# Token slots that carry their own sum, mean, rstd, probability and place: experts that norm, add and scatter to the output in one block

**Profile.** The page is one execution under the profiler, slowest core; times in us unless marked ns, Lnnn a source line. Parts: engine busy times, 40 slices in busy tenths (PEclk is TensorE's granted clock), DMA queues, the critical chain, the costliest instruction groups (busy, mean ns, idle before and its releaser), DMA issues. The chain is left out here.

```text
span 1767.5 us, 29596 instructions
## 1 busy us (share of the span) xinstructions
PE 1199.7 (68%) x8244; PEld 919.8 (52%) x8244; DVE 962.6 (54%) x4652; ACT 416.9 (24%) x1179; POOL 692.5 (39%) x741
## 2 busy tenths in 40 slices
PE   7988976546467878427767716787878682069990
PEld 6856763345367877416667613344544572036660
DVE  5744454888685333263334449199999756301114
ACT  2443223400122222102222203334334210012220
POOL 1210040000766377527767731267777520410005
PEclk9999686556588888658788867767586675579995
DMA  8002001000224556555446544000000000143314
GB/s 275 7 1 73 1 10 46 0 1 3 77 72 129 151 172 179 165 164 139 131 139 190 180 140 134 1 2 2 2 2 2 2 1 0 42 140 105 100 33 119
DMA packets 119475, 138.45 MB, mean 78 GB/s; under 512 B 19204, under 2 KB 99972, under 8 KB 119332
## 3 DMA queue, kind: packets, MB, share of 16 engines
q1 hardware_dynamic: 98324, 93.53, 18.0%
q0 software_dynamic: 18976, 40.20, 7.5%
q10 hardware_dynamic: 2032, 2.98, 0.5%
HBM read 105.34 MB, written 31.31 MB: 77 GB/s over the span
## 5 line engine op out<-in xcount | busy, mean ns | idle before, releaser
L1389 POOL DMA_INDIRECT ring<-xn_rows,source x98 | 103.2, 1053 | 234.1 <-DVE source L1262 180.9
L1428 PE MATMUL bank<-tail,ring 128*96 x900 | 162.1, 318 | 45.7 <-issue 41.7
L1462 DVE COPY arena<-bank 96x256 f32 x225 | 94.7, 421 | 154.1 <-PE bank L1428 135.6
L1428 PE MATMUL bank<-arena,ring 96*128 x900 | 147.0, 315 | 33.6 <-issue 30.5
L1428 PEld LDWEIGHTS bank<-tail,ring 128*96 128x96 f32 x900 | 130.3, 195 | 52.7 <-issue 49.3
L1428 PEld LDWEIGHTS bank<-arena,ring 96*128 96x128 f32 x900 | 136.8, 228 | 37.5 <-issue 37.2
L1462 DVE COPY tail<-bank 128x128 f32 x225 | 65.7, 292 | 118.8 <-PE bank L1428 109.8
L1876 DVE MAX8 tail<-tail 128x8 f32<-128x49 f32 x900 | 106.8, 195 | 41.5 <-ACT tail L1938 41.4
L1409 PE MATMUL bank<-ident,ring 128*96 128x128 f32 (+1 forms) x294 | 76.0, 332 | 77.8 <-DMA ring<-hidden_rows,source 61.8
L1389 POOL DMA_INDIRECT ring<-hidden_rows,source x98 | 92.5, 944 | 69.5 <-DMA hidden_rows<-arena 39.9
L1397 POOL DMA_INDIRECT fk_parts<-ring,target x98 | 95.0, 969 | 48.3 <-ACT ring L1481 30.9
(11 more groups left out here) (285 smaller groups left out, 2550.4 us busy)
## 6 DMA issues: line engine op xcount, KB each, us to landing
ring<-L_ffn_f_know SPq DMA_DIRECT2D x225, 96.0 KB
ring<-L_ffn_r_know SPq DMA_DIRECT2D x225, 96.0 KB
ring<-rk_parts SPq DMA_DIRECT2D x24, 384.0 KB, 3.7
arena<-L_ffn_w SPq DMA_DIRECT2D x16, 576.0 KB, 4.3
arena<-x SPq DMA_DIRECT2D x4, 1920.0 KB, 19.5
moe_in<-zeros SPq DMA_DIRECT2D x1, 3072.0 KB, 12.1
arena<-moe_in SPq DMA_DIRECT2D x8, 384.0 KB, 4.7
moe_out<-arena POOLq DMA_DIRECT2D x8, 384.0 KB, 5.2
```

The source lines that it names most:

```text
L1389: pool.indirect_dma_start(out=self.x[:, t % X_RING, :], out_offset=None, in_=self.rows, in_offset=bass.IndirectOffsetOnAxis(ap=self.m.sour ...
L1428: mm = pe.matmul(m.bank[2 + s % 4][0:self.op, o * WINDOW:(o + 1) * WINDOW], self.w[:, s % W_RING, h, o * self.op:(o + 1) * self.op], self. ...
L1462: dve.tensor_copy(self.product_of[:, :, bass.ds(begins[s % LOADS], WINDOW)], m.bank[2 + s % 4][0:self.op, 0:self.oh * WINDOW].rearrange("q ...
```

**Old kernel.**

| | before |
|---|---|
| median of 3 runs | 1763.36 us |
| lowest, highest | 1757.46, 1774.83 us |
| the profiled execution's own time | 1769.18 us |
| its span in the profile | 1767.5 us |
| PE busy | 1199.7 us (68%) |
| DVE busy | 962.6 us (54%) |
| POOL busy | 692.5 us (39%) |
| ACT busy | 416.9 us (24%) |
| routing's last VectorE instruction starts at | 1520.01 us |
| first row of an expert on PE | 1560.43 us |
| the last expert's last bias add starts at | 1723.94 us |

**Task.**

```python
h = h + _L1_attn_ref(_layernorm(h, axis=-1), ...)
h = h + _L1_ffn_ref(_layernorm(h, axis=-1), ...)   # 64 images x 49 tokens = 3136 rows of 192

def _L1_ffn_ref(x, switch_w, switch_b, w1, b1, w2, b2):
    xf = x.reshape(-1, D)                            # N = 3136, E = 8, F = 768
    capacity = int(1.25 * N / E)                     # 490
    probs = softmax(xf @ switch_w + switch_b)
    prob_max, routes = max(probs), argmax(probs)
    # within an expert, tokens are ranked by probability; rank < capacity is kept
    buf[routes, rank] = xf                           # only the kept tokens
    h = gelu(buf @ w1 + b1)
    o = h @ w2 + b2
    y = where(keep, o[routes, rank], xf)
    return y * prob_max
```

**Change tried.** The rows in SBUF become 196 wide: `m.rows` holds `m.h` and, behind it, the mean, the rstd, the largest probability and 3136 minus the token's number. GpSimd fills these four columns during routing. What is scattered to the slots is this row, not the normed one. Every expert then computes the norm of its rows itself on VectorE, with the mean and the rstd in the row, and after the second product multiplies by the probability, adds the row's sum, and has GpSimd scatter the 128 rows of a tile to their places in the output; empty slots (zeros) point behind its end and are dropped by the bounds check. For all tokens, `h + scale_xn * xn` is computed first by VectorE and stored to the output by ScalarE's queue; the scatters of the experts wait for these stores. Scatter, experts and output are now one block, the loops over experts are unrolled, the loads of the first weights are issued ahead of the wait for the scatters, three buffers hold the experts' rows, and the stage `finish` is gone, with `moe_out`.

```diff
+ROW = D + 4
+MEAN, RSTD, PROB, LEFT = range(D, ROW)
...
     sp.dma_start(m.moe_in[0:MOE_SLOTS, :].rearrange("(t q) d -> q t d", q=P),
-                 m.zeros[:, 0:D].unsqueeze(1).broadcast_to([P, MOE_SLOTS // P, D])).then_inc(m.sems["c_fill_moe"], 16)
+                 m.zeros[:, 0:ROW].unsqueeze(1).broadcast_to([P, MOE_SLOTS // P, ROW])).then_inc(m.sems["c_fill_moe"], 16)
...
+            pool.tensor_copy(m.rows[:, :, MEAN], m.mv[:, :, 0])
+            pool.tensor_copy(m.rows[:, :, RSTD], m.rstd[:, :])
+            pool.tensor_scalar(m.rows[:, :, LEFT], m.pair_id[:, :, 0], -0.25, float(TOKENS), ALU.mult, ALU.add)
+            pool.wait_ge(spread, 1)
+            pool.tensor_copy(m.rows[:, :, PROB], m.prob_max[:, :])
...
-            for t in range(TILES):
-                pool.indirect_dma_start(out=m.moe_in, out_offset=bass.IndirectOffsetOnAxis(
-                    ap=m.moe_slot[:, t:t + 1], axis=0), in_=m.xn[:, t, :], in_offset=None).then_inc(sent, 16)
-            pool.wait_ge(sent, 16 * TILES)
...
+            weights(0)
+            weights(1)
             sp.dma_start(r_down, row_to_all(a["L1_ffn_b2"].rearrange("e d -> (e d)"), EXPERTS * D)).then_inc(bias_ready, 16)
+            sp.wait_ge(sent, 16 * TILES)
+            for e in range(3):
+                tokens(e)
+            for e in range(2, EXPERTS):
+                weights(e)
+                if e + 1 < EXPERTS:
+                    tokens(e + 1)
...
-                    pool.dma_start(slots(m.moe_out, 2 * g + u), o[:, u, :, :]).then_inc(stored[u], 16)
+            pool.wait_ge(s["c_fill_moe"], 16)
+            for t in range(TILES):
+                pool.indirect_dma_start(out=m.moe_in, out_offset=bass.IndirectOffsetOnAxis(
+                    ap=m.moe_slot[:, t:t + 1], axis=0), in_=m.rows[:, t, :], in_offset=None).then_inc(sent, 16)
+            pool.wait_ge(based, 16 * (TURNS + 1))
+            for e in range(EXPERTS):
+                for t in range(ST):
+                    pool.wait_ge(o_out, ST * e + t + 1)
+                    pool.indirect_dma_start(out=out, out_offset=bass.IndirectOffsetOnAxis(
+                        ap=m.out_row[:, e, t:t + 1], axis=0), in_=o[:, e % 2, t, :], in_offset=None,
+                        bounds_check=TOKENS - 1, oob_is_err=False).then_inc(stored[e % 2], 16)
...
+            for g in range(TURNS):
+                act.wait_ge(base_ready, GROUP * (g + 1))
+                t0, t1 = g * GROUP, min((g + 1) * GROUP, TILES - 1)
+                act.dma_start(out[t0 * P:t1 * P, :].rearrange("(j q) d -> q j d", q=P), m.xn[:, t0:t1, :]).then_inc(based, 16)
...
+            def base(t):
+                xn_row = m.xn[:, t, :]
+                dve.scalar_tensor_tensor(xn_row, xn_row, m.scale_xn[:, t:t + 1], m.h[:, t, :], ALU.mult, ALU.add)\
+                    .then_inc(base_ready, 1)
+
+            def normalise(e):
+                v = e % 3
+                dve.wait_ge(x_ready[v], 16 * (e // 3) + 16)
+                if e >= 2:
+                    dve.wait_ge(turned, e - 1)
+                dve.tensor_scalar(m.out_row[:, e, :], x[:, v, :, LEFT], -1.0, float(TOKENS), ALU.mult, ALU.add)
+                for t in range(ST):
+                    dve.tensor_scalar(xn[:, e % 2, t, :], x[:, v, t, 0:D], x[:, v, t, MEAN:MEAN + 1],
+                                      x[:, v, t, RSTD:RSTD + 1], ALU.subtract, ALU.mult).then_inc(normed, 1)
...
+                    dve.wait_ge(o_ready, ST * e + t + 1)
+                    dve.tensor_tensor(o[:, u, t, :], m.bank[4 + t][:, 0:D], r_down[:, e * D:(e + 1) * D], ALU.add)\
+                        .then_inc(with_bias, 1)
+                    dve.wait_ge(with_bias, ST * e + t + 1)
+                    dve.scalar_tensor_tensor(o[:, u, t, :], o[:, u, t, :], x[:, v, t, PROB:PROB + 1], x[:, v, t, 0:D],
+                                             ALU.mult, ALU.add).then_inc(o_out, 1)
+
+            for t in range(TILES):
+                base(t)
+            for e in range(2):
+                normalise(e)
+            lift_x(0)
             dve.wait_ge(bias_ready, 16)
+            for e in range(EXPERTS):
+                if e + 1 < EXPERTS:
+                    lift_x(e + 1)
+                if e + 2 < EXPERTS:
+                    normalise(e + 2)
+                rows(e)
...
-        p.stage(scatter_to_experts, m)
-        p.stage(experts, m, a)
-        p.stage(finish, m, out)
+        p.stage(experts, m, a, out)
```

More of the change, by code:

```diff
@@ L77, in __init__ @@
             ("feat_gathered", X_RING), ("feat_sent", O_RING), ("rest_gathered", X_RING), ("rest_sent", O_RING),
-            ("moe_sent", 1), ("ex_stored", 2), ("fin_gathered", GROUP))}
+            ("moe_sent", 1), ("ex_stored", 2))}
     def sb(self, name, shape, dt=F32):
@@ L2097, in _ @@
             mm.then_inc(back_turned, 1)
+        @block.gpsimd
+        def _(pool):
+            pool.tensor_copy(m.rows[:, :, MEAN], m.mv[:, :, 0])
[3 more added lines that the diff above has]
+            pool.tensor_copy(m.rows[:, :, PROB], m.prob_max[:, :])
         @block.scalar
@@ L2183, in _ @@
             then(dve.tensor_scalar(route, value, 0.0, None, ALU.is_equal))
-            then(dve.tensor_tensor(low, value, route, ALU.add))
-            then(dve.tensor_scalar(m.moe_row[:, :], low, -1.0, None, ALU.add))
             then(dve.tensor_tensor(low, route, m.own_row[:, :], ALU.mult))
@@ L2189, in _, with experts @@
             then(dve.tensor_scalar(m.moe_slot[:, :], value, -1.0, None, ALU.add))
[L2191 to L2202, removed]
-            for t in range(TILES):
-                pool.indirect_dma_start(out=m.moe_in, out_offset=bass.IndirectOffsetOnAxis(
-                    ap=m.moe_slot[:, t:t + 1], axis=0), in_=m.xn[:, t, :], in_offset=None).then_inc(sent, 16)
-            pool.wait_ge(sent, 16 * TILES)
-def experts(nc, p, m, a):
-    s = m.sems
[L2213 to L2217, removed]
+            dve.tensor_tensor(m.scale_xn[:, :], m.prob_max[:, :], route, ALU.mult)
+def experts(nc, p, m, a, out):
+    sent, stored, based = p.software["moe_sent"][0], p.software["ex_stored"], m.sems["out_stored"]
+    s = m.sems
+    x_ready, w_ready = [[p.sem(f"ex_{n}{u}") for u in range(k)] for n, k in (("x_ready", 3), ("w_ready", 2))]
+    bias_ready, base_ready = p.sem("ex_bias_ready"), p.sem("ex_base_ready")
+    normed, turned, xt_out, h_ready, h_out, o_ready, with_bias, o_out = [p.sem("ex_" + n) for n in (
+        "normed", "turned", "xt_out", "h_ready", "h_out", "o_ready", "with_bias", "o_out")]
     at = [0]
@@ L2226, in experts @@
     FC = HIDDEN // P
-    x = area(P, 2 * ST * D).rearrange("q (u t d) -> q u t d", u=2, t=ST)
+    x = area(P, 3 * ST * ROW).rearrange("q (u t d) -> q u t d", u=3, t=ST)
+    xn = area(P, 2 * ST * D).rearrange("q (u t d) -> q u t d", u=2, t=ST)
     xt = area(DH, 2 * 2 * EXPERT_SLOTS).rearrange("q (u h n) -> q u h n", u=2, h=2)
@@ L2233, in experts @@
     r_down = area(P, EXPERTS * D)
[L2234 to L2239, removed]
+    w1_dram = a["L1_ffn_w1"].rearrange("e (h q) n -> e q h n", h=2)
+    w2_dram = a["L1_ffn_w2"].rearrange("e (f q) n -> e q f n", q=P)
     with nc.Block() as block:
@@ L2244, in _ @@
         def _(sp):
[L2245 to L2255, removed]
@@ L2257, in _, with weights @@
-            for e in range(2):
-                load(e, e, None)
-            sp.dma_start(r_down, row_to_all(a["L1_ffn_b2"].rearrange("e d -> (e d)"), EXPERTS * D)).then_inc(bias_ready, 16)
-            with sp.Fori(0, EXPERTS // 2 - 1) as g:
-                for u in range(2):
-                    load(2 * g + (2 + u), u, 2 * g + u)
+            def weights(e):
+                u = e % 2
+                if e >= 2:
+                    sp.wait_ge(h_ready, (e - 1) * FC)
+                sp.dma_start(w1[:, u, :, :], w1_dram[e]).then_inc(w_ready[u], 16)
+                if e >= 2:
+                    sp.wait_ge(o_ready, (e - 1) * ST)
+                sp.dma_start(w2[:, u, :, :], w2_dram[e]).then_inc(w_ready[u], 16)
@@ new lines, in tokens @@
+            def tokens(e):
+                if e >= 3:
+                    sp.wait_ge(o_out, (e - 2) * ST)
+                sp.dma_start(x[:, e % 3, :, :], m.moe_in[e * EXPERT_SLOTS:(e + 1) * EXPERT_SLOTS, :]
+                             .rearrange("(t q) d -> q t d", q=P)).then_inc(x_ready[e % 3], 16)
+            weights(0)
+            weights(1)
+            sp.dma_start(r_down, row_to_all(a["L1_ffn_b2"].rearrange("e d -> (e d)"), EXPERTS * D)).then_inc(bias_ready, 16)
+            sp.wait_ge(sent, 16 * TILES)
@@ L2264, in _ @@
+            for e in range(3):
[4 more added lines that the diff above has]
+                    tokens(e + 1)
         @block.gpsimd
         def _(pool):
-            with pool.Fori(0, EXPERTS // 2) as g:
-                for u in range(2):
-                    pool.wait_ge(o_out, ST * (2 * g + u + 1))
-                    pool.dma_start(slots(m.moe_out, 2 * g + u), o[:, u, :, :]).then_inc(stored[u], 16)
+            pool.wait_ge(s["c_fill_moe"], 16)
```

(106 more changed lines are left out.)

**Effect.** Faster: a run takes 1.5% less time than it did.

The changed kernel took 1733.79 us (median of 4 runs, 1723.72 to 1738.41), the kernel before, run beside it, 1765.99 us. The ratio is 0.9847, with a 95% interval of 0.98 to 0.9893: some 27 us faster, between 19 and 35; the two medians themselves lie 32.2 us apart. Forecast were 1721 us and a gain of 42.

What follows compares the result with a forecast made beforehand. GpSimd's scatters, TensorE's experts and a tail of gathers, adds and stores were taken to run one after another. Gains of 38 + 1.5 + 2, about 42 us off the median, gave 1721 us, range 1705 to 1736.

Steps and rivals of the forecast that it cites:

- The main cause: Behind the last product: gathers, adds and stores go, as each 128-row tile is added and scattered on leaving TensorE; some 38 us.
- the tail: From last bias add to end of span: 43.6 us before, about 5 us after, so some 38 us removed.
- the way from routing to the first product: Before the first product: rows load sooner and weights are ready, but VectorE's norms take most back; 1 to 2 us gained.
- the loop over experts: Experts' loop, unrolled: no table load (1.28 us) after the first, against three before, partly hidden; 2 us gained.
- What is added lies off the path: 25 adds and stores run under the scatters, VectorE's norms under products; four scatters (about 5 us) fit an expert's 19 to 20.
- The end: Behind the last product: bias add 0.36 us, a similar VectorE instruction, issue 1 us, landing 2.3 us, semaphores; about 5 us.
- The table loads: In the experts' loop: three loads of 1.28 us, partly hidden, go with unrolling; 2 us gained.
- The rival: Bounds-checked scatters at 6.5 us each on GpSimd outlast the products, ending at about 1785 us; chance of over 1% slower 0.02.

**Why the gain was smaller than predicted.**

**The main cause was right.** The change is faster because the tail behind the last expert is gone: the store of the experts' results, a block boundary, 25 gathers that GpSimd issues 1.25 us apart, and the last stores. From the last bias add to the end the kernel took 43.6 us before and 9.0 us after, 34.6 us less, where the whole stretch from the write of the slots to the end became 33.9 us shorter; the other differences nearly cancel. With the merged block, the early weights, three buffers and the unrolled loops, but with the old tail, the kernel took 0.9959 of the time before (0.9924 to 0.9994), and that stretch came to 243.2 us, against 247.9 before and 214.1 with the whole change.

**The size was 8 us too large: 42 forecast, 33.9 in that stretch (27 us, 19 to 35, in the timed runs).** From the 1763.36 us on which the forecast stood, the measured ratio gives 1736 us, the upper end of the range of 1705 to 1736. Against the terms of the sum, the tail gave 34.6 us for 38, the way from routing to the first product lost 3.6 where 1.5 were to be gained, and the loop over experts gave 2.8 for 2. Two steps failed.

**"What is added lies off the path" was wrong for the 25 adds of `h + scale_xn * xn`: 5.9 us.** They were put under the scatters, since VectorE is idle there. But the scatters are issued by GpSimd, one behind the other, and bound the stretch; and GpSimd's second scatter stood still until VectorE's adds had run. It took 6.78 us instead of 0.96 and ended 0.8 us behind the last of 25 adds that ran back to back for 8.3 us; the first, also beside the adds, took 1.23. Without the adds, but with all DMA traffic, no scatter took more than 1.12 us and the stretch from the slots to the end fell by 6.0 us; with the adds, and with the weights' loads and the stores moved behind the scatters, the 6.78 us were there again. Forecast was a gain of 1.5 us between routing and the first product; measured was a loss of 3.6 (scatters 5.9 longer, the block boundary gone 2.4 shorter, the rest about even, where the weights lie ready and VectorE's norms come in). Without the adds the same way was 2.4 us shorter than before, so the rest of that term was sound.

The Trainium skill, SBUF — State Buffer, section "Who interferes with whom", says that a VectorE instruction with two inputs in SBUF contends with a GpSimd instruction that reads SBUF. The adds have two inputs in SBUF and the scatter's indices lie there; the 6.78 us agree. The same section of the Trainium skill infers that a two-input `tensor_tensor` leaves the making of descriptors free; here the scatter was held up, and the measurement decides. The trace of the kernel before could have warned: in an earlier layer one gather took 7.86 us beside a scan of 6.62 us on VectorE with two inputs in SBUF, and another 3.34 us beside an add and multiply of 3.49 us. It also has the opposite: in the old tail, gathers issued beside runs of five adds in a loop, with two inputs in SBUF as well, took 0.94 to 1.12 us. That the adds held the scatter is shown; why those runs held no gather is not.

**The end took 9.0 us and not 5: 4 us.** The forecast counted two adds, an issue and a landing behind the last product. These take about 4 us (1712.9 to 1716.7 us). What it left out is that GpSimd runs a drain when it leaves a block, and that, behind DMAs that have landed, the drain's time goes with the number of DMAs that GpSimd issued since the last one. The drains were 0.71 us behind 8 DMAs, 2.09 behind 25 (both in the kernel before), 2.75 behind 33 (one block with the old tail) and 4.71 behind the 57 of the changed kernel: 0.08 us each. By joining the blocks, the change moved the drain for the 25 scatters to the very end, and added 32 DMAs to it. In the kernel before, the drain of the last block was over at 1764.7 us, beside the last stores, and the end waited for these. With drains placed where GpSimd is idle, the last one took 0.37 us and the end came 3.05 us behind the start of the last issue instead of 7.4; with only the last wait moved from GpSimd to SyncE it came after 6.0, since the drain stayed.

**The table loads were sized well enough: 2 us forecast, 2.8 measured.** The loop over experts had four loads of Gelu's table in it, the unrolled one has one, under the scatters, and the seven experts behind the first take 134.2 us instead of 137.1. Three steps from expert to expert had a load and took 20.0 us, against 19.24 without one: 2.2 of the 2.8 us; the rest is 0.09 us in each step.

**The rival did not come about.** It had the bounds-checked scatters take GpSimd 6.5 us each, a price that no row of the kernel before gives, and outlast the products, to an end at about 1785 us (208 us from 1580 are 1788). A scatter with a bounds check takes 0.98 us on GpSimd, and the four of an expert are over before the next expert's first. Nor do the norms and second adds on VectorE hold up TensorE: an expert takes 19.15 us from first product to first product, against 19.2 to 20.0 before.

What stays open is the part ahead of routing. It was 11.3 us shorter in the profile after than in that before, but over five profiles with the new rows it started routing at 1446 to 1469 us, and in two with the old ones at 1462 and 1463; a small effect of the wider rows there can be neither shown nor ruled out.

**What to carry to other kernels.**

An engine that looks idle is not free: before work is moved onto VectorE beside a stretch that GpSimd's indirect DMAs bound, look in the trace before for the longest of GpSimd's issues, and for what VectorE ran beside them (here 7.86 us beside one scan, where 0.95 is usual); the usual length alone does not warn. Or put that work where GpSimd has nothing to issue. When a gather and a store of its own are replaced by scatters straight to the output, the price of the last block's closing goes with the number of DMAs that GpSimd issued in it; drain it where it idles, or issue fewer. And where the part ahead of the change varies by more than the term in question, compare stretches that begin at the last instruction the two kernels share.

**What the runs showed of the hardware that was not expected.**

- GpSimd, once held, was not let in between VectorE's instructions: a scatter that began at 1510.90 us was over only at 1517.68, behind the run of 25 adds that ended at 1516.85, though each add is 0.41 us. One long instruction seems to hold it as well: 7.86 us for a gather beside a scan of 6.62 us. Gathers beside runs of five adds in a loop were not held so (0.94 to 1.12 us); the cause of that difference is open.
- GpSimd's drain at the end of a block, behind DMAs that had landed, fits 0.05 us and 0.082 us for each DMA issued since the drain before (0.37, 0.71, 2.09, 2.75 and 4.71 us for 4, 8, 25, 33 and 57).
- The record of a drain with no wait ahead of it opens before the last issues are over: one of 17.6 us began at 1548.8 us, while scatters were issued until 1563.95, and ended at 1566.4. Its end can be read, its length cannot.
